# First tiles of a transformer block loaded in quarters and normalised in halves, with later tiles issued by GpSimd between the weight chunks

## The chip, the cores and the metric

The kernel runs on all 8 cores of one Trainium2 chip. The metric is the device time in microseconds of the slowest core; a kernel's time is the median of its runs. Each core works on one half of one sequence and exchanges nothing with the others. The engines are TensorE (PE), VectorE (DVE), ScalarE (ACT), GpSimd (POOL) and SyncE (SP), and 16 DMA engines of the core serve the queues of SP, ACT and GpSimd.

## What is computed

A parallel transformer block over x of 4 x 2048 x 2048: a layernorm, then causal attention with 16 query heads and one shared key and value head, and a gated feed-forward part, both on the same normalised input and both added to x.

```python
xn = _layernorm(x, axis=-1)
q = (xn @ Wq).reshape(4, 2048, 16, 128)
k = xn @ Wk                                  # one head of 128
v = xn @ Wv
attn = softmax(where(causal, q k^T / sqrt(128), -inf))
attention = (attn v).reshape(4, 2048, 2048) @ Wo + bo
gate = einsum('bsd,hd->bsh', xn, w_gate)     # hidden size 8192
up = einsum('bsd,hd->bsh', xn, w_up)
ffn = einsum('bsh,dh->bsd', silu(gate) * up, w_down)
x = x + attention + ffn
```

## The kernel before

A core owns 1024 rows of one sequence (every second one), which are the 8 own tiles 0 to 7 of 128 rows each, and reads the other 1024 rows (tiles 8 to 15) only for keys and values. The own tiles stay in `y_sb` in float32, where the results are added up. The normalised and transposed own rows stay in `xnT` in bfloat16, 16 blocks of 128 features by 1024 rows.

**Work on PE.** The feed-forward part is cut into 16 blocks of 512 hidden features. A block has 16 slots and a down projection. A slot is one group: 16 matmuls of 128 features by 512 rows (half of the own rows, `th` 0 for tiles 0 to 3, `th` 1 for tiles 4 to 7) into one of four PSUM banks, `ring4`. Its weights are one chunk, 128 x 2048 in bfloat16, which arrives by a DMA of GpSimd that casts from float32 and lies in a ring of 8 chunks, `gu_ring`. In block 0 the slots have the order of `FIRST`: slots 0 to 7 are gate and up of four chunk pairs for tiles 0 to 3, with chunks 0 to 7, and slots 8 to 15 are the same chunks for tiles 4 to 7. Behind slots 13 and 15 PE makes the own keys and values (`own_keys_values`, which needs the weights wkv); then comes block 0's down projection (`back("down", 0)`, L554), and the other half's tiles 8 to 15 are normalised within block 1. Query projections, attention scores and the output projection are spread over the later blocks. Everything behind slot 15 has the same order in both kernels.

**A tile's way at the start.** Each step is on another engine and waits by a semaphore:
- SP issues the load of the tile (`sync_program`, L329): tiles 0 to 3 at once, tiles 4 and 5 when chunk 3 has landed, 6 and 7 when chunk 5 has. Each is one DMA of 1 MB with a semaphore of its own (`d_own`).
- DVE takes the moments (`moments`): four `bn_stats` of 512 columns (L714), an aggregate (L717) and the addition of epsilon (L719).
- GpSimd raises to the power -0.5 (`rstd`, L379), DVE makes the shift (`shift`, L723).
- ACT normalises into bfloat16 (`normalise`, L605), 2048 columns in one instruction.
- PE transposes the sixteen 128 x 128 blocks (`transposes`, L434) in two halves of eight, into two PSUM places.
- DVE copies the first half into `xnT` (`xnt_out`, L727), ACT the second (L610).

**Who sets the order.** Each engine's program is a list written out by hand, and an engine takes its instructions strictly in that order. On PE the start is transposes of tiles 0, 1, 2; the half of slot 0 for tiles 0 and 1 (`part`, L489); tile 3; the other half of slot 0; slots 1 to 5 (`group`, L504); tile 4; slot 6; tile 5; slot 7; halves of slots 8 and 9; tiles 6 and 7; their other halves; slots 10 to 15. ACT applies tanh to each gate group and DVE multiplies (`after_group`, L739 and L743), which frees the bank. GpSimd's queue (`gpsimd_program`) has chunks 0 and 1 behind the landing of tile 1, the next chunks between the powers of tiles 1 to 3, then wkv, and the first weights of the down projection (`load_back`). SP begins the loads of the other half when wkv has landed.

## Time and profile before

| what | value |
|---|---|
| median of 3 runs | 1764.97 us (1764.06 to 2065.5) |
| the profiled execution, its own time | 1763.81 us |
| span of its slowest core | 1762.1 us |
| spans of its eight cores | 1759.1 to 1762.1 us |
| mean granted TensorE clock, core 2 | 0.998 |
| PE busy | 1724.3 us, 98% of the span |
| DVE, ACT, POOL busy | 1027.3, 370.1, 128.5 us |
| moved by DMA | 184.23 MB, mean 105 GB/s |

The profile is of one execution, on its slowest core. A time at the start of a row counts from the span's start. A row of the timeline has start, duration, engine, line, operation, the tile written and the tiles read, the shape and the count; in brackets stands how long the engine was idle before it and what ended that. The end of a matmul is modelled, so the next row's start is the better measure of a duration.

### The profile page before, as it was taken

Reading aid. Unit: us, or ns where it says so; the run is one execution under the profiler, and the core shown is the slowest. Engines: PE = TensorE matmul, PEld = TensorE weight load, DVE = VectorE, ACT = ScalarE, POOL = GpSimd, SP = SyncE. Lnnn points to the kernel's source line nnn. Section 1 sums busy time; section 2 is a strip of 40 time slices with the busy share of each in tenths; the row PEclk is TensorE's granted clock in tenths of the full one; section 3 lists DMA queues with packets and bytes.
Section 4 is the critical chain, followed back from the end, with each engine's and each line's share of the span. In section 5 each row is a group of like instructions: output and inputs, shape, how many; then the busy total and the mean of one; then the engine's idle time right before and its main releaser. Section 6 shows DMA issues by size and latency. Waiting matters only on the chain.

```text
span 1761.9 us, 25812 instructions; the slowest of 8 cores (1759.1 to 1762.1 us)
## 1 busy us (share of the span) xinstructions
PE 1724.3 (98%) x8784; PEld 833.9 (47%) x8784; DVE 1027.3 (58%) x1864; ACT 370.1 (21%) x726; POOL 128.5 (7%) x246
## 2 busy tenths in 40 slices
PE   5799999999999999999999999999999999999998
PEld 3455544444444444444444444444444444444443
DVE  3446444666556677467667575577666735555625
ACT  3313303222232211331221314311213110000000
POOL 1110100000000000001000000000000000000100
PEclk9999999999999999999999999999999999999999
DMA  9857455756576576478356574775565655533514
GB/s 208 200 87 154 97 95 74 123 92 103 98 111 112 87 115 106 68 117 136 71 85 116 84 124 80 113 115 97 82 98 99 105 107 96 96 59 61 96 26 191
DMA packets 190445, 184.23 MB, mean 105 GB/s; under 512 B 157808, under 2 KB 157936, under 8 KB 187120
## 3 DMA queue, kind: packets, MB, share of 16 engines
q0 software_dynamic: 32400, 118.50, 42.0%
q1 hardware_dynamic: 157632, 63.99, 17.4%
q8 instruction: 75, 1.23, 0.3%
q14 instruction: 50, 0.41, 0.1%
q10 hardware_dynamic: 288, 0.10, 0.0%
HBM read 254.90 MB, written 8.39 MB: 149 GB/s over the span
## 4 chain that ended last, share of the span: by engine, by line
PE 95%; DMA 3%; DVE 1%; ACT 0%; issue 0%; POOL 0%; SPq 0%; DVEq 0%; ACTq 0%; POOLq 0%
PE ring L504 54%; PE ring L554 31%; PE score L519 4%; PE avps L532 4%; DMA y_sb<-x_own 2%; DMA gu_ring<-wu_l 1%; DVE ln_st L714 1%; PE ring L489 0%; PE score L452 0%; PE score L456 0%; PE score L472 0%; PE score L465 0%; DVE stats L758 0%; ACT probs L655 0%; PE avps L434 0%
## 5 line engine op out<-in xcount | busy, mean ns | idle before, releaser
L504 PE MATMUL ring<-xnT,gu_ring 128*128 128x512 bf16 x4560 | 1020.0, 379 | 0.0
L504 PEld LDWEIGHTS ring<-xnT,gu_ring 128*128 128x128 bf16 x4560 | 444.9, 98 | 516.9 <-issue 1.4
L791 DVE TENSOR_TENSOR y_sb<-y_sb,ring 128x512 f32<-128x512 f32 x640 | 436.1, 687 | 107.6 <-PE ring L554 106.0
L554 PE MATMUL ring<-wd_sb,hact 128*128 128x512 bf16 x2048 | 444.8, 379 | 0.6 <-DVE y_sb L791 0.6
L554 PEld LDWEIGHTS ring<-wd_sb,hact 128*128 128x128 bf16 x2048 | 200.1, 98 | 242.6 <-issue 1.6
L655 ACT ACTIVATE probs<-score,stats 128x1024 bf16<-128x1024 f32 (+2 forms) x192 | 172.0, 896 | 588.6 <-DVE stats L755 588.6
L755 DVE TENSOR_REDUCE stats<-score 128x1 f32<-128x1024 f32 (+3 forms) x128 | 131.1, 1024 | 128.0 <-PE score L519 121.3
L752 DVE TENSOR_TENSOR score<-score,mask_sb 128x256 f32<-128x256 f32 x128 | 55.3, 432 | 197.7 <-PE score L519 197.7
L636 ACT ACTIVATE gated<-ring 128x512 f32<-128x512 f32 x128 | 76.3, 596 | 423.5 <-PE ring L504 418.8
L739 DVE SCALAR_TENSOR_TENSOR gated<-gated,ring 128x512 f32<-128x512 f32 x128 | 87.4, 683 | 124.0 <-ACT gated L636 124.0
L743 DVE SCALAR_TENSOR_TENSOR hact<-gated,ring 128x512 bf16<-128x512 f32 x128 | 87.6, 684 | 96.8 <-PE ring L504 96.2
L554 PE MATMUL ring<-wd_sb,qaT 128*128 128x512 bf16 x512 | 111.2, 379 | 0.0
L519 PE MATMUL score<-kT,qaT 128*128 128x512 bf16 (+1 forms) x320 | 93.5, 357 | 1.9 <-ACT probs L655 1.9
L366 POOL DMA_DIRECT2D gu_ring<-wg_l x64 | 34.3, 536 | 657.2 <-PE ring L504 584.2
L554 PEld LDWEIGHTS ring<-wd_sb,qaT 128*128 128x128 bf16 x512 | 50.1, 98 | 60.4
L532 PE MATMUL avps<-probsT,v_sb 128*128 128x256 bf16 x576 | 73.3, 273 | 0.1
L532 PEld LDWEIGHTS avps<-probsT,v_sb 128*128 128x128 bf16 x576 | 56.1, 98 | 16.6 <-issue 2.7
L758 DVE TENSOR_REDUCE stats<-score 128x1 f32<-128x256 f32 (+3 forms) x64 | 52.8, 825 | 6.6
L374 POOL DMA_DIRECT2D wd_sb<-wd_l x64 | 33.8, 529 | 293.0 <-PE ring L554 293.0
L519 PEld LDWEIGHTS score<-kT,qaT 128*128 128x128 bf16 x320 | 30.0, 98 | 43.3 <-issue 10.7
L366 POOL DMA_DIRECT2D gu_ring<-wu_l x64 | 33.9, 529 | 220.9 <-PE ring L504 176.9
L654 ACT ACTIVATE stats<-stats 128x1 f32<-128x1 f32 x64 | 18.9, 296 | 134.2 <-DVE stats L760 134.2
(64 smaller groups left out, 499.1 us busy)
## 6 DMA issues: line engine op xcount, KB each, us to landing
gu_ring<-wg_l POOLq DMA_DIRECT2D x64, 512.0 KB, 6.5
gu_ring<-wu_l POOLq DMA_DIRECT2D x64, 512.0 KB, 7.6
wd_sb<-wd_l POOLq DMA_DIRECT2D x64, 512.0 KB, 7.3
y_sb<-x_own SPq DMA_DIRECT2D x8, 1024.0 KB, 14.9
probsT<-x_oth SPq DMA_DIRECT2D x8, 1024.0 KB, 6.3
gu_ring<-wq_l POOLq DMA_DIRECT2D x16, 512.0 KB, 5.8
wd_sb<-wo_l POOLq DMA_DIRECT2D x16, 512.0 KB, 7.1
y<-y_sb SPq DMA_DIRECT2D x7, 1024.0 KB, 3.9
```

Of the source, the lines that this page charges most:

```text
L366: E.dma_start(out=gu_ring[:, n % N_CHUNK * 2048:(n % N_CHUNK + 1) * 2048], in_=chunk_src[n]).then_inc(d_gu[n % N_CHUNK], 16)
L504: mm = E.matmul(out, w[:, dc * 128:(dc + 1) * 128], xnT[:, dc * 1024 + th * 512: dc * 1024 + (th + 1) * 512], start=(dc == 0), stop=(dc == ...
L519: mm = E.matmul(score2[:, lo:hi], qa(sub.head, sub.tk), kT[:, sub.key0 + lo: sub.key0 + hi], start=True, stop=True)
L532: mm = E.matmul(avps[:, 0:256], v_sb[:, jt * 128:(jt + 1) * 128], pair_T(pair)[:, jt, :, :], start=(jt == 0), stop=(jt == n - 1))
L554: mm = E.matmul(out, lhs, wd_sb[:, es * 2048 + i * 512: es * 2048 + (i + 1) * 512], start=(i == 0), stop=(i == 3))
L636: E.activation(gated[:, (n - 1) % 2 * 512:((n - 1) % 2 + 1) * 512], ring[k % N_RING], AF.Tanh, scale=0.5).then_inc(a_tanh, 1)
L655: E.activation(prob(sub), score2[:, 0:sub.cols], AF.Exp, bias=negm(sub), accum_out=zsum(sub)).then_inc(a_exp, 1)
L739: E.scalar_tensor_tensor(buf, buf, 1.0, ring[k % N_RING], ALU.add, ALU.mult).then_inc(v_ring, 1)
L743: E.scalar_tensor_tensor(hact[:, hq * 1024 + th * 512: hq * 1024 + (th + 1) * 512], buf, 0.5, ring[k % N_RING], ALU.mult, ALU.mult).then_i ...
L752: E.tensor_add(diagonal, diagonal, mask_sb[:, :]).then_inc(v_mask, 1)
L755: E.reduce_max(negm(sub), score2[:, 0:sub.cols], axis=AX.X, negate=True).then_inc(v_max, 1)
L791: E.tensor_add(ysl, ysl, ring[k % N_RING]).then_inc(v_ring, 1)
```

## The change

Tiles 0 to 3 are loaded by SP in 16 DMAs of 512 columns, each with a semaphore of its own (`d_first`), and DVE waits for each quarter before its `bn_stats` (`quarter`). DVE's list there puts the first quarter of the next tile ahead of the shift and the copy. ACT normalises every tile in two halves of 1024 columns, each with its own increment of `a_xn`, and PE waits for the half that it transposes. Tiles 4 to 7 are no longer SP's: GpSimd issues tile 4 behind chunk 4 and tiles 5, 6 and 7 behind chunk 7 (`load_own`), and wkv behind the power of tile 6 instead of tile 5. On PE slot 1 is split like slot 0, slots 2 to 6 run before tile 4 is transposed, and slots 8 to 11 are done tile by tile in parts of 128 columns. ACT's and DVE's lists follow that.

```diff
         def sync_program(E):
-            for t in range(NT):
-                if t >= 4:
-                    E.wait_ge(d_gu[3 + (t - 4) // 2 * 2], 16)
-                E.dma_start(out=x_tile(t), in_=x_own_d[t * 128:(t + 1) * 128, :]).then_inc(d_own[t], 16)
+            for t in range(4):
+                for i in range(4):
+                    E.dma_start(out=x_tile(t)[:, i * 512:(i + 1) * 512],
+                                in_=x_own_d[t * 128:(t + 1) * 128, i * 512:(i + 1) * 512]).then_inc(d_first[t][i], 16)
             E.wait_ge(d_wkv, 16)
...
+            def load_own(t):
+                E.dma_start(out=x_tile(t), in_=x_own_d[t * 128:(t + 1) * 128, :]).then_inc(d_own[t], 16)
...
             rstd(0)
-            E.wait_ge(d_own[1], 16)
+            E.wait_ge(d_first[1][3], 16)
             load_chunk(0)
             load_chunk(1)
...
             load_chunk(4)
+            load_own(4)
             load_chunk(5)
             load_chunk(6)
             load_chunk(7)
+            for t in range(5, NT):
+                load_own(t)
             rstd(4)
             rstd(5)
+            rstd(6)
             E.dma_start(out=wkv_sb, in_=wkv_d).then_inc(d_wkv, 16)
-            rstd(6)
             rstd(7)
...
             def transposes(t):
-                E.wait_ge(a_xn, t + 1)
                 if t == 0:
                     E.wait_ge(d_const, 32)
                 for half in range(2):
+                    E.wait_ge(a_xn, 2 * t + half + 1)
...
             part(0, 0, 2)
             transposes(3)
+            part(1, 0, 2)
             part(0, 2, 4)
-            for j in range(1, 6):
+            part(1, 2, 4)
+            for j in range(2, 7):
                 group(j)
             transposes(4)
-            group(6)
-            transposes(5)
             group(7)
-            part(8, 4, 6)
-            part(9, 4, 6)
-            transposes(6)
-            transposes(7)
-            part(8, 6, 8)
-            part(9, 6, 8)
-            group(10)
-            group(11)
+            for t in range(4, NT):
+                for j in range(8, 11):
+                    part(j, t, t + 1)
+                if t + 1 < NT:
+                    transposes(t + 1)
+                part(11, t, t + 1)
...
-                E.activation(xn_nat(t), x_tile(t), AF.Identity,
-                             bias=ln(t, 29), scale=ln(t, 28)).then_inc(a_xn, 1)
+                for half in range(2):
+                    E.activation(xn_nat(t)[:, half * 1024:(half + 1) * 1024],
+                                 x_tile(t)[:, half * 1024:(half + 1) * 1024], AF.Identity,
+                                 bias=ln(t, 29), scale=ln(t, 28)).then_inc(a_xn, 1)
...
+            for i in range(4):
+                quarter(0, i)
+            variance(0)
+            quarter(1, 0)
             shift(0)
+            quarter(1, 1)
+            quarter(1, 2)
+            quarter(1, 3)
+            variance(1)
+            for t in range(2, 4):
+                quarter(t, 0)
+                shift(t - 1)
+                xnt_out(t - 2)
+                quarter(t, 1)
+                quarter(t, 2)
+                quarter(t, 3)
+                variance(t)
+            xnt_out(2)
+            shift(3)
             xnt_out(3)
...
+            for j in range(4, 7):
+                after_group(j)
+            xnt_out(4)
             moments(5)
+            after_group(7)
             shift(5)
...
+            for t in range(6, NT):
+                moments(t)
+                xnt_out(t - 1)
+                shift(t)
             xnt_out(7)
```

On PE, from the first half group to slots 10 and 11, the order before is this (`kT` and `v_sb` hold the normalised tiles 2 and 3, then 6 and 7, `probs` the others; `turn`, `avps` and `score` are where transposes go):

```order
L489 MATMUL ring<-xnT,gu_ring 128x256 x16
L434 MATMUL score<-id_sb,v_sb 128x128 x16
L489 MATMUL ring<-xnT,gu_ring 128x256 x16
L504 MATMUL ring<-xnT,gu_ring 128x512 x80
L434 MATMUL turn<-id_sb,probs 128x128 x8
L434 MATMUL avps<-id_sb,probs 128x128 x8
L504 MATMUL ring<-xnT,gu_ring 128x512 x16
L434 MATMUL score<-id_sb,probs 128x128 x16
L504 MATMUL ring<-xnT,gu_ring 128x512 x16
L489 MATMUL ring<-xnT,gu_ring 128x256 x32
```

And from the same first half group now:

```order
L498 MATMUL ring<-xnT,gu_ring 128x256 x16
L443 MATMUL score<-id_sb,v_sb 128x128 x16
L498 MATMUL ring<-xnT,gu_ring 128x256 x48
L513 MATMUL ring<-xnT,gu_ring 128x512 x80
L443 MATMUL turn<-id_sb,probs 128x128 x8
L443 MATMUL avps<-id_sb,probs 128x128 x8
L513 MATMUL ring<-xnT,gu_ring 128x512 x16
L498 MATMUL ring<-xnT,gu_ring 128x128 x48
L443 MATMUL score<-id_sb,probs 128x128 x16
L498 MATMUL ring<-xnT,gu_ring 128x128 x64
```

Three half groups stand together behind tile 3, the five full groups are slots 2 to 6 instead of 1 to 5, and tile 5 (`score<-id_sb,probs`) comes behind three quarter groups on tile 4.

On GpSimd, from the first chunk to wkv, with the semaphores waited for, before:

```order
L366 DMA gu_ring<-wg_l 128x2048 [waits d_own1]
L366 DMA gu_ring<-wu_l 128x2048
L379 TENSOR_TENSOR ln_st<-ln_st,half_c 128x1 [waits v_eps]
...
L366 DMA gu_ring<-wg_l 128x2048
L366 DMA gu_ring<-wu_l 128x2048
L366 DMA gu_ring<-wg_l 128x2048
L366 DMA gu_ring<-wu_l 128x2048
L379 TENSOR_TENSOR ln_st<-ln_st,half_c 128x1 [waits v_eps] x2
L398 DMA qaT<-wkv_l 128x4096
```

and now:

```order
L368 DMA gu_ring<-wg_l 128x2048 [waits d_first1_3]
L368 DMA gu_ring<-wu_l 128x2048
L385 TENSOR_TENSOR ln_st<-ln_st,half_c 128x1 [waits v_eps]
...
L368 DMA gu_ring<-wg_l 128x2048
L373 DMA y_sb<-x_own 128x2048
L368 DMA gu_ring<-wu_l 128x2048
L368 DMA gu_ring<-wg_l 128x2048
L368 DMA gu_ring<-wu_l 128x2048
L373 DMA y_sb<-x_own 128x2048 x3
L385 TENSOR_TENSOR ln_st<-ln_st,half_c 128x1 [waits v_eps] x3
L408 DMA qaT<-wkv_l 128x4096
```

Tile 4 stands between chunks 4 and 5, tiles 5 to 7 behind chunk 7, and wkv one power later (x3 instead of x2). SP's list loses the four loads that waited for chunks 3 and 5.

## Rows read from the trace of the kernel before

**Rows 1.** The page: PE's busy tenths in 40 slices; the chain by engine.
```profile
PE   5799999999999999999999999999999999999998
...
PE 95%; DMA 3%; DVE 1%; ACT 0%; issue 0%; POOL 0%; SPq 0%; DVEq 0%; ACTq 0%; POOLq 0%
```

**Rows 2.** Timeline of PE, 0 to 140 us (columns as told above).
```profile
15.80 1.01 PE L434 MATMUL turn<-id_sb,probs 128*128 128x128 bf16 x8 [15.80 <-ACT probs L605]
...
26.11 3.37 PE L489 MATMUL ring<-xnT,gu_ring 128*128 128x256 bf16 x16
...
31.62 1.91 PE L489 MATMUL ring<-xnT,gu_ring 128*128 128x256 bf16 x16 [1.25 <-ACT xnT L610]
...
56.75 1.05 PE L434 MATMUL score<-id_sb,probs 128*128 128x128 bf16 x16 [1.61 <-ACT probs L605]
...
65.45 5.32 PE L489 MATMUL ring<-xnT,gu_ring 128*128 128x256 bf16 x32 [4.19 <-DVE xnT L727]
...
73.82 3.65 PE L489 MATMUL ring<-xnT,gu_ring 128*128 128x256 bf16 x32 [1.27 <-ACT xnT L610]
...
112.09 27.79 PE L554 MATMUL ring<-wd_sb,hact 128*128 128x512 bf16 x128
```

**Rows 3.** The chain that ended last, in order of time: start, duration, what.
```profile
1.07 8.06 DMA y_sb<-x_own
...
21.42 10.67 DMA gu_ring<-wu_l
...
77.48 13.81 PE ring L504 x64
...
94.74 3.57 PE score L472 x64
```

**Rows 4.** SP's x_own loads (ns of issue, first and last issue): all; tile 3; tiles 6, 7.
```profile
L329 SPq DMA_DIRECT2D y_sb<-x_own x8: 328/420/1288, 1.1 to 40.2; - x8
...
L329 SPq DMA_DIRECT2D y_sb<-x_own x1: 1288/1288/1288, 2.5 to 2.5; - x1
...
DMA to landing us min/median/max: 17.7/17.7/17.7
...
DMA to landing us min/median/max: 14.0/15.1/16.2
```

**Rows 5.** GpSimd's loads of chunk 0 and of wkv, us from issue to landing.
```profile
gu_ring<-wg_l POOLq DMA_DIRECT2D x1, 512.0 KB, 9.3
...
qaT<-wkv_l POOLq DMA_DIRECT2D x1, 1024.0 KB, 12.0
```

**Rows 6.** Stretches: busy us of each engine; at the end PEclk, DMA share, GB/s.
```profile
2.00:20.00 18.00, 1.86 (x16) 1.63 (x16) 8.97 (x19) 5.75 (x5) 2.88 (x5) 1.00 0.97 261
20.00:56.00 36.00, 31.31 (x192) 18.25 (x192) 16.47 (x36) 13.34 (x11) 5.42 (x10) 1.00 0.99 222
...
60.00:70.00 10.00, 5.81 (x33) 3.93 (x32) 4.78 (x10) 4.46 (x4) 2.67 (x5) 0.83 0.67 110
```

**Rows 7.** Timelines of DVE (tile 5's moments and shift) and of ACT (tile 3).
```profile
49.98 2.48 DVE L714 BATCH_NORM_STATS2 ln_st<-y_sb 128x6 f32<-128x512 f32 x4 [1.39 <-DMA y_sb<-x_own]
...
53.88 0.21 DVE L723 TENSOR_SCALAR ln_st<-ln_st 128x1 f32<-128x1 f32 x1 [0.80 <-POOL ln_st L379]
...
26.47 2.09 ACT L605 ACTIVATE v_sb<-y_sb,ln_st 128x2048 bf16<-128x2048 f32 x1 [1.39 <-DVE ln_st L723]
```

**Rows 8.** Timeline of POOL: the issues of chunk 0 and of wkv.
```profile
13.12 0.69 POOL L366 DMA_DIRECT2D gu_ring<-wg_l  x1
...
53.73 0.58 POOL L398 DMA_DIRECT2D qaT<-wkv_l  x1
```

**Rows 9.** The end: stretches with full output tiles, with 256 KB pieces; their landing.
```profile
1740.00:1753.00 13.00, 13.00 (x62) 5.86 (x60) 10.37 (x16) 0.00 (x0) 0.00 (x0) 1.00 0.78 323
...
1757.00:1759.00 2.00, 0.00 (x0) 0.00 (x0) 0.00 (x0) 0.00 (x0) 0.00 (x0) 1.00 1.05 374
...
y<-y_sb SPq DMA_DIRECT2D x4, 256.0 KB, 3.7
```

More of the change, by code:

```diff
@@ L297, in build_nc @@
         d_const, d_bo, d_wkv = sem("d_const"), sem("d_bo"), sem("d_wkv")
-        d_own = [sem(f"d_own{t}") for t in range(NT)]
+        d_own = {t: sem(f"d_own{t}") for t in range(4, NT)}
+        d_first = [[sem(f"d_first{t}_{i}") for i in range(4)] for t in range(4)]
         d_oth = [sem("d_oth0"), sem("d_oth1")]
@@ L677, in scalar_program @@
             after_group(4)
-            normalise(5)
+            after_group(6)
             xnt_out(4)
-            normalise(6)
-            after_group(6)
-            xnt_out(5)
-            normalise(7)
-            xnt_out(6)
-            xnt_out(7)
+            for t in range(5, NT):
+                normalise(t)
+                xnt_out(t)
             after_group(8)
@@ L710, in vector_program, with quarter, variance @@
         def vector_program(E):
+            def quarter(t, i):
+                E.wait_ge(d_first[t][i], 16)
+                bn = E.bn_stats(ln(t, i * 6, 6), x_tile(t)[:, i * 512:(i + 1) * 512])
+                if i == 3:
+                    bn.then_inc(v_st, 1)
+            def variance(t):
+                E.wait_ge(v_st, t + 1)
+                E.bn_aggr(ln(t, 25, 2), ln(t, 0, 24)).then_inc(v_agg, 1)
+                E.wait_ge(v_agg, t + 1)
+                E.tensor_scalar_add(ln(t, 27), ln(t, 26), 1.0e-5).then_inc(v_eps, 1)
             def moments(t):
@@ L803, in after_slot @@
                     bias(C.bias_at[j])
-            moments(0)
+            for i in range(4):
+                quarter(0, i)
+            variance(0)
+            quarter(1, 0)
             shift(0)
-            for t in range(3):
-                moments(t + 1)
-                xnt_out(t)
-                shift(t + 1)
+            quarter(1, 1)
[9 more added lines that the diff above has]
+                quarter(t, 3)
+                variance(t)
+            xnt_out(2)
+            shift(3)
             xnt_out(3)
```

19 lines of the change are left out of this document (2 added, 17 removed).

## The prediction

> **What bounds the kernel now.** I read the page first: the chain that ended last is PE for 95% and DMA for 3%, and PE's slices are at 9 tenths from the third on, at 5 and 7 before [rows 1]. So almost nothing is left to win but at the start. Then PE's own timeline there [rows 2]: it does nothing until 15.80, and block 0's down projection (L554) begins at 112.09. The program behind that point is unchanged and bound by PE, so what the start saves is kept to the end.
>
> What PE has to do before 112.09: a full group of 16 matmuls of 512 columns takes 3.45 us (four in 13.81), 64 matmuls of 128 columns 3.57, hence 0.89 for the sixteen transposes of a tile, and 3.45 + 3.57 = 7.02 for a pair of own keys and values [rows 3]. From 26.11, where the first half group begins, there are 16 groups (55.2), the transposes of tiles 3 to 7 (4.5) and two pairs (14.0): 73.7 us in 86.0. The 12.3 that are over stand in rows 2: four waits of 1.25, 1.61, 4.19 and 1.27 (8.3 in all); the first half group, 3.37 instead of half of 3.45; and the two halves at 65.45, 5.32 instead of 3.45. The ten microseconds of that last stretch have a granted clock of 0.83, others 1.00 [rows 6]: behind 4.19 us of idleness PE ran for some time at 1.2 instead of 2.4 GHz, at a price of 1.9.
>
> Next, who is waited for. The chain in order of time [rows 3] goes through the load of tile 0 (8.06) and of weight chunk 3 (issued at 21.42, landed at 32.1); for tile 5's load DVE stands until 49.98 [rows 7]. The DMA engines have a share of 0.97 from 2 to 20 us and 0.99 from 20 to 56 [rows 6], so they are the real limit, and what can be changed is in which order they serve. Tile 3, issued at 2.5, lands 17.7 later, at 20.2 [rows 4]. Chunk 0, issued at 13.12 [rows 8], takes 9.3 [rows 5] and lands at 22.4. From chunk 3 on, SP's queue and GpSimd's are served side by side, so tiles 4 and 5 hold up chunks 5 to 7. Tile 7, issued at 40.2, lands 16.2 later, at 56.4 [rows 4]. Between 32.1 and 56.4 four chunks and four tiles land, 1 MB each in HBM (a chunk becomes 512 KB on the way): 3.04 us each.
>
> **The change, part by part.**
>
> *Quarters of tiles 0 to 3.* The bytes stay, 4 DMAs become 16. At the median of 0.42 an issue [rows 4] they cost SP 6.7 us, and it has nothing else then. DVE now needs only the last quarter's statistics behind the landing, 0.62 instead of 2.48 [rows 7]: 1.9 us earlier for tile 0. The rate of the quarters is not in the trace. Bounds: the last output pieces, 256 KB in rows of 2 KB, move at 374 GB/s with a share of 1.05, the full output tiles before them at 323 with 0.78 [rows 9], so 14% less for the same busy time: at worst 2.5 us over the 18 up to tile 3. At best nothing, since the loads run at 261 GB/s here [rows 6], below either. I take nothing, as for the full tiles. The Trainium skill ("DMA: Bandwidth & Descriptors", Rules for kernel authors) asks for 1 MiB or more per DMA, and its fit gives each transfer about 2.0 us on top of its bytes; sixteen quarters one behind another would take some 40 us, as an estimate from that page. In this trace tile 0 takes 8.06 [rows 3] and the fourth 17.7 from nearly the same issue [rows 4], so such fixed times overlap in a queue.
>
> *Halves of the normalisation.* ACT's 2.09 for 2048 columns [rows 7] becomes two of about 1.1, and PE's first eight transposes start one of them earlier. Together tile 0's transposes come at about 13 instead of 15.80. It costs ACT 0.1 to 0.2 a tile, beside idle time.
>
> *DVE's new order.* The first quarter of the next tile lies where DVE waited 0.80 for GpSimd's power [rows 7]. Tile 3's xn is then normalised by 24.6, 4.4 behind its landing, instead of 28.6.
>
> *What begins first.* PE's first half group needs tiles 0 and 1 transposed and copied (about 21.6 now) and chunk 0. GpSimd issues chunk 0 once tile 1 has landed, as before, so it lands at about 22.4 and is the last. The half group begins there instead of at 26.11: **3.7 us**.
>
> *Order on PE.* The parts of slots 0 and 1 do the same matmuls in 256 columns, half of 3.45 each: nothing. Slots 8 to 11 go tile by tile in 128 columns: 0.893 for 16 against a quarter of 3.45, 0.863. Sixteen times 0.03 is **a loss of 0.5**.
>
> *Tiles 4 to 7 in GpSimd's queue.* An issue costs GpSimd 0.6 or 0.7 [rows 8]; four more shift nothing, as its next work, tile 4's power, is wanted only at 41. It is now one queue, served in order. From chunk 3 at 32.1 by steps of 3.04: chunk 4 at 35.1, tile 4 at 38.2, chunks 5, 6, 7 at 41.2, 44.3, 47.3, tiles 5, 6, 7 at 50.3, 53.4, 56.4. PE, counted on from 22.4 with the first half group still slow: half group to 25.8, transposes of tile 3 to 26.7, three half groups to 31.9, slots 2 to 6 to 35.3, 38.8, 42.2, 45.7, 49.1, tile 4's transposes to 50.0, slot 7 to 53.5, tile 4's parts of slots 8 to 10 to 56.2. Every chunk is there in time; the closest is chunk 5 (41.2, wanted at 42.2). DVE begins tile 5's moments at 50.3. As with the old tile 5 it takes 3.9 from there to the shift (49.98 to 53.88) [rows 7], then come ACT's halves, ended at 55.7 and 56.8. So PE waits 0.2 there, and some 0.1 or 0.2 in each of the next tiles, where DVE needs 4.1 and PE 4.5 a tile; it is through slot 11 at about 71. With four groups and two pairs (27.9) the down projection begins at 98.9 by this count. The waits of 8.3 become 0.6, and without one of 4.19 the slow stretch of 1.9 goes too.
>
> The Trainium skill ("DMA: Bandwidth & Descriptors", SWDGE vs HWDGE vs iDMA) wants plain transfers on SP or ACT, as GpSimd writes its descriptors into SBUF by software, where DVE can lock it out; by the rule the four issues would be longer than SP's. In the trace GpSimd's issues of a chunk and of wkv take 0.69 and 0.58 [rows 8], SP's 0.42 [rows 4]: some 0.2 more each, all of it beside idle time of GpSimd.
>
> *Moved behind.* Wkv is issued after tile 6's power, at about 58.3 instead of 53.73 [rows 8], and took 12.0 [rows 5]: 70.3, wanted by PE at about 78. The first tile of the other half is issued then; at 17.7, the slowest load above, it is there at 88, wanted by DVE behind slot 13, at 79. DVE would stand 9 us, but PE next needs it for a bank in the down projection, at 98.9, so this is covered.
>
> **The sum.** 3.7 + 8.3 + 1.9 - 0.5 - 0.6 = 12.8. I take off 0.8 for hand-overs between engines that the count leaves out: 12.0. The profiled execution took 1763.8 us (its span 1762.1), so 1751.8. It lies 1.2 under the median of the runs, 1764.97, from which I get **1753.0**. Own range 1749 (no wait left, chunk 0 half a microsecond earlier, the clock up sooner) to 1756 (the 2.5 of slower quarters).
>
> **The rivals.**
>
> *The single queue is slower than two.* Tiles 0 to 3 landed 3.7 apart (9.1 to 20.2), not 3.04. At 3.7 a megabyte chunk 5 comes at 43.2 (1.0 late), tile 5 at 54.3 and tile 7 at 61.7. From there moments, shift, halves, transposes, copy and parts take 12.5 and the rest 27.9: 102.1 instead of 98.9, and with chunk 0 to 3 late by up to 1.4 as well, a gain of 7 to 9: 1757. For it: GpSimd's queue serves alone in the trace for a short stretch only. Against it: there chunks 0 to 3 land in 9.7 us, 3.2 each.
>
> *The start is no earlier, and the waits move.* If the quarters are 14% slower, PE starts 2.5 later, and if each of tiles 5 to 7 also waits for its load as now, most of the 8.3 come back: 1 us gained, 1764. Against it: chunk 0's landing, not the tiles', is what ends last, and DVE now has a quarter less to do behind each landing.
>
> *Slower: each quarter pays its own latency.* The 256 KB output pieces took 3.7 from issue to landing [rows 9]; sixteen in a row are 59, and tile 3 would land at 60 instead of 20.2. Behind that landing stand 4.4 to its transposes, 70.3 of PE's work and about 1 of waits: the down projection at 136, 24 us later, 1789. It decides from a landing of tile 3 at 36 on. Against it: the fixed times of the full tiles overlap, above.
>
> *It does nothing, as the DMA engines bind anyway.* They are full up to 56 us either way. But the work that PE does behind the last landing would have to stay what it is now, 56 us; the new order leaves under 43 behind tile 7.
>
> **How the numbers follow.** Forecast 0.73, single queue slower 0.15, waits that move (or nothing at all) 0.07, slower 0.05. The range may leave out 2 in 10: 1748 to 1760 holds the forecast with room for my count, and the second case. 2% is 35 us, about what a measurement of this kernel can tell from no change; no case reaches it but a worse form of the slower one: 0.01 faster, 0.97 within, 0.02 slower.
>
> **What would show it.** In the new profile: tile 0's transposes at 13, the first half group at 22.4, slots 2 to 6 without a wait, tile 5 landed near 50 and tile 7 near 56, no granted clock under 1.00 between 30 and 100 us, and the down projection at about 100. I am wrong if tile 3 lands well behind 20.2, if chunk 5 is waited for, if tiles 5 to 7 make PE wait more than 1 us, or if PE stands in the down projection for a bank.

## The result, and the profile after

| what | before | after |
|---|---|---|
| median of the runs | 1764.97 us | 1758.37 us |
| ratio, 95% interval | | 0.9968 [0.9957, 0.9978] |
| the profiled execution | 1763.81 us | 1761.7 us |
| spans of its eight cores | 1759.1 to 1762.1 us | 1753.2 to 1760.2 us |

The change gains 6.6 us by these medians, 5.6 by the ratio; 12.0 were forecast. The two medians are over all nine executions of each kernel, in two and three of which a die ran slowly at a lower granted clock; without those they are 1764.6 and 1758.3, and the ratio and all times further below leave such executions out. The profiled execution has one late core, 7, at 1760.2 us, where the slowest core of the other five stands at 1756.6 to 1756.8. Its spans spread over 7 us instead of 3:

```profile
core 3: 1753.2 us, clock 0.999
...
core 7: 1760.2 us, clock 0.997
```

PE's timeline on core 7, the slowest, answers to [rows 2] (same columns):

```profile
14.65 1.01 PE L443 MATMUL turn<-id_sb,probs 128*128 128x128 bf16 x8 [14.65 <-ACT probs L613]
...
22.64 1.01 PE L443 MATMUL turn<-id_sb,kT 128*128 128x128 bf16 x8 [2.01 <-ACT kT L613]
...
25.43 2.84 PE L498 MATMUL ring<-xnT,gu_ring 128*128 128x256 bf16 x16 [0.65 <-DMA gu_ring<-wg_l]
31.53 2.14 PE L443 MATMUL score<-id_sb,v_sb 128*128 128x128 bf16 x16 [3.26 <-ACT v_sb L613]
33.46 7.43 PE L498 MATMUL ring<-xnT,gu_ring 128*128 128x256 bf16 x48
40.73 17.43 PE L513 MATMUL ring<-xnT,gu_ring 128*128 128x512 bf16 x80
...
65.97 0.61 PE L443 MATMUL score<-id_sb,probs 128*128 128x128 bf16 x8 [0.78 <-ACT probs L613]
67.13 0.61 PE L443 MATMUL score<-id_sb,probs 128*128 128x128 bf16 x8 [0.56 <-ACT probs L613]
...
68.99 2.84 PE L498 MATMUL ring<-xnT,gu_ring 128*128 128x128 bf16 x48 [0.35 <-ACT xnT L619]
...
74.28 2.17 PE L498 MATMUL ring<-xnT,gu_ring 128*128 128x128 bf16 x36 [0.67 <-ACT xnT L619]
77.12 0.83 PE L498 MATMUL ring<-xnT,gu_ring 128*128 128x128 bf16 x12 [0.66 <-issue]
```

Slots 2 to 6 (x80) run without a wait, as forecast. The other steps are late: the first half group at 25.43 instead of 22.4, 3.26 us of idleness before tile 3, and behind tile 4 a wait of 0.35 to 0.8 at nearly every step. Block 0's down projection begins at 111.5 here and at 103.9 on core 3.

Why tile 3 is late, in SP's loads, DVE's timeline and the chain in order of time:

```profile
L330 SPq DMA_DIRECT2D y_sb<-x_own x16: 395/430/3943, 1.1 to 13.3; - x16
...
DMA to landing us min/median/max: 3.2/7.0/14.2
```
```profile
27.58 0.69 DVE L720 BATCH_NORM_STATS2 ln_st<-y_sb 128x6 f32<-128x512 f32 x1 [4.74 <-DMA y_sb<-x_own]
```
```profile
4.66 3.94 SPq L330
...
13.26 14.23 DMA y_sb<-x_own
```

The last quarter of tile 3 lands at 27.5, where the full tile landed at 20.2 [rows 4]; one issue of SP took 3.94 us instead of 0.43, and the last was made at 13.26 instead of 2.5. The stretches, against [rows 6]:

```profile
2.00:20.00 18.00, 3.42 (x29) 2.74 (x30) 10.02 (x22) 6.76 (x7) 2.88 (x5) 1.00 0.96 237
20.00:56.00 36.00, 29.85 (x173) 18.20 (x172) 12.46 (x25) 11.96 (x13) 6.45 (x12) 0.91 1.03 212
```

At nearly the same share of busy DMA engines 237 GB/s move instead of 261 (means over the eight cores: 242 instead of 263), and PE's clock, 1.00 before, is at 0.91 in the second stretch: behind the 3.26 us of idleness the three half groups take 7.27 us (33.46 to 40.73) instead of the 5.24 of core 3. Single cores say little here, so the comparisons below use means over the eight cores of each profiled execution (landings and starts in us; waits: PE's idle time over 0.1 us between the first half group and the down projection; work: what else lies between them; each value is rounded by itself):

| kernel | tile 3 | chunk 0 | chunk 7 | tile 5 | tile 7 | first half group | waits | work | down projection |
|---|---|---|---|---|---|---|---|---|---|
| before | 20.0 | 22.2 | 52.3 | 49.6 | 56.8 | 25.2 | 8.7 | 77.9 | 111.7 |
| after | 24.0 | 24.8 | 50.3 | 53.7 | 59.4 | 25.1 | 4.1 | 77.7 | 106.9 |
| e1_full_tiles | 19.4 | 21.6 | 46.4 | 50.4 | 55.7 | 24.1 | 3.1 | 76.7 | 104.0 |
| e5_full_loop | 19.4 | 21.5 | 46.4 | 49.7 | 55.7 | 24.1 | 0.9 | 76.4 | 101.4 |
| e12_copy_and_part_first | 19.1 | 21.4 | 46.5 | 50.3 | 55.8 | 21.8 | 1.5 | 78.1 | 101.3 |

From the down projection on, each takes the same 1649.0 to 1649.5 us. The mean start of the down projection comes 4.9 us earlier than before, 0.1 by the start, 4.6 by waits, 0.2 by work. No run takes the new order on PE apart from the halves of the normalisation, so the 4.6 belong to both together.

### The profile page after: what moved, and what is told of

It is laid out like the page before. It is cut to its first block, busy times and chain, and to the rows that moved or that the text cites. A ratio compares the mean times of both kernels' runs of the same rounds, so it can differ in the third digit from the quotient of the medians.

```text
span 1760.2 us, 26244 instructions; the slowest of 8 cores (1753.2 to 1760.2 us)
## 1 busy us (share of the span) xinstructions
PE 1726.5 (98%) x8960; PEld 841.4 (48%) x8960; DVE 1027.7 (58%) x1864; ACT 374.3 (21%) x742; POOL 130.5 (7%) x250
## 4 chain that ended last, share of the span: by engine, by line
PE 96%; DVE 1%; ACT 1%; DMA 1%; SPq 1%; issue 1%; DVEq 0%; POOL 0%; ACTq 0%; POOLq 0%
PE ring L513 54%; PE ring L563 31%; PE score L528 4%; PE avps L541 4%; PE ring L498 1%; DMA y_sb<-x_own 1%; SPq L330 1%; PE score L461 0%; PE score L465 0%; PE score L481 0%; PE score L474 0%; DVE stats L774 0%; ACT probs L664 0%; PE avps L443 0%; PE turn L443 0%
## 5 line engine op out<-in xcount | busy, mean ns | idle before, releaser
L513 PE MATMUL ring<-xnT,gu_ring 128*128 128x512 bf16 x4512 | 1009.4, 379 | 0.0
L513 PEld LDWEIGHTS ring<-xnT,gu_ring 128*128 128x128 bf16 x4512 | 440.4, 98 | 511.3 <-issue 1.0
L807 DVE TENSOR_TENSOR y_sb<-y_sb,ring 128x512 f32<-128x512 f32 x640 | 436.0, 687 | 107.2 <-PE ring L563 105.9
L771 DVE TENSOR_REDUCE stats<-score 128x1 f32<-128x1024 f32 (+3 forms) x128 | 131.1, 1024 | 128.7 <-PE score L528 122.0
```

Source lines behind the costliest of these rows:

```text
L513: mm = E.matmul(out, w[:, dc * 128:(dc + 1) * 128], xnT[:, dc * 1024 + th * 512: dc * 1024 + (th + 1) * 512], start=(dc == 0), stop=(dc == ...
L771: E.reduce_max(negm(sub), score2[:, 0:sub.cols], axis=AX.X, negate=True).then_inc(v_max, 1)
L807: E.tensor_add(ysl, ysl, ring[k % N_RING]).then_inc(v_ring, 1)
```

## Experiments

Line numbers of rows are those of each kernel, a few off those above. Times are medians; ratios are to the kernel before, run on the same chip. Not all runs shared a chip, and the kernel before varied by up to 1.5 us between the groups of runs, so steps under 2 us are read from the mean start of the down projection first.

| kernel | us | ratio [95%] | down projection, mean (range) |
|---|---|---|---|
| e1_full_tiles | 1755.7 | 0.9956 [0.9941, 0.9970] | 104.0 (102.7 to 105.1) |
| e2_half_tiles | 1756.1 | 0.9962 [0.9948, 0.9976] | 103.3 (101.6 to 105.8) |
| e3_before_quarters | 1765.9 | 1.0014 [1.0005, 1.0024] | 113.5 (111.7 to 114.6) |
| e4_loop_order | 1760.4 | 0.9981 [0.9971, 0.9991] | 105.9 (100.7 to 109.6) |
| e5_full_loop | 1753.1 | 0.9945 [0.9932, 0.9958] | 101.4 (100.5 to 101.8) |
| e6_own_on_sp | 1760.0 | 0.9981 [0.9971, 0.9990] | 106.9 (103.3 to 110.1) |
| e7_quiet | 1755.2 | 0.9957 [0.9943, 0.9971] | 103.6 (102.7 to 104.2) |
| e8_half_stats | 1755.5 | 0.9972 [0.9946, 0.9998] | 103.3 (101.1 to 105.2) |
| e9_full_loop_sp | 1753.7 | 0.9947 [0.9933, 0.9960] | 102.0 (101.1 to 102.7) |
| e10_full_loop_quiet | 1753.1 | 0.9942 [0.9927, 0.9957] | 101.2 (100.6 to 102.0) |
| e11_part_first | 1758.4 | 0.9970 [0.9959, 0.9982] | 106.7 (105.5 to 108.1) |
| e12_copy_and_part_first | 1753.4 | 0.9941 [0.9927, 0.9954] | 101.3 (100.0 to 102.7) |
| e13_copy_first | 1754.0 | 0.9945 [0.9931, 0.9958] | 101.6 (100.5 to 103.0) |

### The quarters: e1, e2, e3

e1 and e2 are the changed kernel with tiles 0 to 3 in one DMA each (rows of 8 KB), or in two (4 KB); DVE waits for those. e3 is the kernel before with quarters alone.

```diff
-                for i in range(4):
-                    E.dma_start(out=x_tile(t)[:, i * 512:(i + 1) * 512],
-                                in_=x_own_d[t * 128:(t + 1) * 128, i * 512:(i + 1) * 512]).then_inc(d_first[t][i], 16)
+                E.dma_start(out=x_tile(t), in_=x_own_d[t * 128:(t + 1) * 128, :]).then_inc(d_first[t][0], 16)
```

> The changed kernel, with tiles 0 to 3 loaded again in one DMA each; all the rest of the change stays. Theory S (small rows: the 2 KB rows of the quarters take longer per byte and get a smaller share of the DMA engines beside the chunks, so all later loads are some 3 us behind): tile 3 lands at about 20 instead of 21.7 to 27.5, chunk 4 at 34.5 to 35.5 instead of 37 to 38.5, the first half group begins at 22.5 to 23.5 instead of 24.5 to 25.8, the down projection at 101.5 to 103.5 on every core, and the time is 1754 to 1756, 3 to 5 under the changed kernel; the core that was last (111.5) loses most. Theory L (the loss is in the hand-overs of the tile loop and in the order, not in the loads): chunk 4 still lands at 37 to 38, since the order of the queues sets it, the down projection moves by under 1, time 1757 to 1759, or 1 to 2 more, as DVE has its first statistics later.

> The changed kernel, with tiles 0 to 3 in two DMAs of 1024 columns each (rows of 4 KB). Theory S: between the two others, chunk 4 lands at about 36, the down projection at 102.5 to 105, time 1755 to 1757. Theory L: as the changed kernel, 1757 to 1759.

> The kernel before, with only the loads of tiles 0 to 3 in quarters (DVE waits for each quarter, its order is the old one). Theory S: tile 3 lands 2 to 6 later, chunk 0 1.5 to 3 later than 22.4, chunks 1 to 7 and tiles 4 to 7 3 later, so the down projection begins 2 to 3.5 later than before: 1767 to 1769, slower than before. Theory L: the quarters cost nothing, DVE is 1.9 earlier with tile 0, and the time is 1763 to 1765.

Full tiles bring tile 3 from 24.0 back to 19.4 and every later load with it, 3 to 4 us earlier; the down projection begins 2.9 us earlier and the time is 2.7 lower (2.1 by the ratios). That is a little less than expected: the half group (24.1) and the down projection lie behind the ranges given. On the old kernel quarters alone cost 1.8 us at the down projection and 2.3 in time, also less than expected but clear of the interval. So the quarters are a loss of 2 to 3 us inside a change that gains 6. The same stretch of e1 (its core 6):

```profile
2.00:20.00 18.00, 3.18 (x26) 2.50 (x27) 9.35 (x20) 6.52 (x7) 2.88 (x5) 1.00 0.95 265
```

265 GB/s (mean over the cores 268). Halves lie between at the landings: tile 3 lands at 19.0 to 23.5 instead of 18.4 to 20.0. The mean down projection is even 0.6 earlier than e1's, and the time, which the slowest core sets, is 0.4 higher.

Two things change with the quarters, and no run parts them: the rows are 2 KB instead of 8, and SP issues the last load at 9.4 to 13.3 us instead of 2.5, when chunk 0 is already near. The lower rate alone, 242 against 263 GB/s over 18 us, is 1.5 of the 4.0 us that tile 3 is later. And the long issue of core 7 is no single accident: in each of the four kernels with quarters (changed kernel, e3, e4, e6) one core of the eight has such an issue, 3.94, 4.05, 2.74 and 3.28 us, begun at 4.3 to 4.7 us. With full tiles none is over 1.31, in ten kernels.

### What holds up the first half group: e8, then e11, e12 and e13

Even with chunk 0 there at 21.6, e1 begins at 24.1. I first took DVE's pace for the cause. e8 is e1 with the moments of tiles 0 to 3 from their first 1024 columns only (two `bn_stats` a tile instead of four: half of the statistics is left out).

> Full tiles, with the moments of tiles 0 to 3 taken from the first 1024 of their 2048 columns alone (half of the statistics is left out). Theory D (DVE's own pace, some 4 us a tile, holds up tile 2's transposes, which stand ahead of the first half group on PE, so that the group begins at 24 although chunk 0 is there at 21.5): the group begins at 22 to 22.8, the down projection 1.2 to 2 earlier than 103.9, time 1754 to 1755. Rival (the landings of the tiles set the pace): the group still begins at 23.5 to 24.

The half group moved by 0.6 us, to 23.5, the down projection by 0.6, and the time by 0.2, so theory D fell. With half of the statistics gone only 0.6 of the 2.5 us between chunk 0's landing and the half group came back: DVE's pace is a part of it and not the main one. Next I laid it to PE's order, with tile 2's transposes ahead of the half group. e11 is e5 (below) with the two exchanged:

```diff
-            transposes(2)
             part(0, 0, 2)
+            transposes(2)
```

> The kernel of e5_full_loop with one change on PE: the first half group of slot 0 (tiles 0 and 1) stands ahead of tile 2's transposes instead of behind them. Theory T (the first half group begins at 24.1 and not at chunk 0's landing, 21 to 22, because tile 2's transposes stand ahead of it): it begins within 0.3 of chunk 0's landing, 21.1 to 22.3; tile 2's transposes follow at about 25.4 and take 1 instead of 2 us, and as 2 us of work move into idle time while 0.9 come back, the down projection begins 0.8 to 1.4 earlier, at a mean of 100.0 to 100.6, and the time is 1751.7 to 1752.5. Rival (the start is paced by the tiles anyway: the half group is begun early, but tile 3's transposes, behind tile 2's copy, or later tile 5's load, 49 to 50, take it back): the first half group at 21.1 to 22.3 as well, but new waits of PE of 1 us or more up to 60, down projection at 101 to 101.8, 1752.7 to 1753.5.

Both theories fell. The half group began at 24.0 all the same, the down projection came 5.3 us later (106.7) and the time rose by as much. PE's and ACT's timelines of core 7, where chunk 0 is there at 20.8, show why:

```profile
23.42 3.57 PE L496 MATMUL ring<-xnT,gu_ring 128*128 128x256 bf16 x16 [3.93 <-ACT xnT L619]
```
```profile
20.01 2.37 ACT L613 ACTIVATE kT<-y_sb,ln_st 128x1024 bf16<-128x1024 f32 x2 [0.78 <-DVE ln_st L739]
22.29 0.99 ACT L619 COPY xnT<-score 128x1024 bf16<-128x1024 bf16 x1
...
28.86 2.37 ACT L613 ACTIVATE v_sb<-y_sb,ln_st 128x1024 bf16<-128x1024 f32 x2 [5.58 <-DVE ln_st L739]
```

PE waits for ACT's copy of tile 1 (x1 at 22.29), which stands in ACT's list behind tile 2's normalisation (`normalise(t + 1)` ahead of `xnt_out(t)`). And with tile 2 transposed later, DVE's copy of it, ahead of tile 3's shift, keeps tile 3's normalisation until 28.86. Of the 5.3 us, 2.3 are waits; the rest is work that PE did more slowly behind them, with a granted clock of 0.96 from 20 to 60 us on seven of the eight cores (1.00 on all cores of e5). e12 has both mended, with e11's order on PE; e13 has them with e5's.

```diff
-            for t in range(3):
-                normalise(t + 1)
-                xnt_out(t)
-            xnt_out(3)
+            normalise(1)
+            xnt_out(0)
+            xnt_out(1)
+            normalise(2)
+            normalise(3)
+            xnt_out(2)
+            xnt_out(3)
...
-            xnt_out(2)
             shift(3)
+            xnt_out(2)
             xnt_out(3)
```

> The kernel of e11_part_first (first half group ahead of tile 2's transposes on PE) with two more moves: on ACT the copy of tile 1's transposes stands ahead of tile 2's normalisation (and that of tile 2 behind tile 3's normalisation), and on DVE the shift of tile 3 ahead of the copy of tile 2. In e11 the first half group waited 3.9 to 4.7 us for ACT's copy of tile 1, which stood behind tile 2's normalisation (core 7: copy 22.29 to 23.3, half group at 23.42), and tile 3's normalisation stood behind DVE's copy of tile 2. Theory A (that place in ACT's list, and not PE's, keeps the first half group from chunk 0's landing): it begins at 21.1 to 22.6, within 0.3 of the landing of chunk 0; tile 3's transposes without a wait over 0.5; down projection at a mean of 100.2 to 101.0 against 101.4 in e5; time 1752 to 1753. Rival (the tiles pace it further on): the half group begins then as well, but PE waits 1 us or more for ACT before tile 3's transposes or slot 1, down projection at 101.2 to 103, 1753 to 1755.

> The kernel of e5_full_loop with the moves on ACT and DVE of e12_copy_and_part_first, but PE's order as in e5: tile 2's transposes ahead of the first half group. Theory A with PE's order as the second gate: tile 2's normalisation begins 0.5 later (behind the copy), its transposes end at 24.3 to 24.6, and the first half group begins there, at a mean of 24.3 to 24.8, so nothing is won: down projection at 101.4 to 102, 1753 to 1754. Rival (only ACT's place counts): the half group begins at 23.5 or earlier and the down projection at 100.9 or earlier.

Now the half group stands at chunk 0's landing (e12, core 7):

```profile
22.35 3.37 PE L496 MATMUL ring<-xnT,gu_ring 128*128 128x256 bf16 x16 [1.75 <-DMA gu_ring<-wg_l]
```

Its mean start is 21.8 in e12, 24.4 in e13 and 24.0 in e11: ACT's list and PE's each hold it to 24 alone, and only both together let it go. But nothing was kept; the down projection begins at 101.3 (e5: 101.4). Of the 2.3 us, 0.9 are tile 2's transposes, which ran in idle time and now stand behind; 0.5 are new waits, for tile 3's normalisation and, on five cores, for DVE in the tile loop, which begins tile 5's moments only at its landing, as on core 0 (DVE's timeline, then PE's):

```profile
50.54 2.47 DVE L736 BATCH_NORM_STATS2 ln_st<-y_sb 128x6 f32<-128x512 f32 x4 [3.35 <-DMA y_sb<-x_own]
```
```profile
59.95 1.95 PE L496 MATMUL ring<-xnT,gu_ring 128*128 128x128 bf16 x32 [0.78 <-DVE xnT L746]
```

Most of the remaining 0.8 lies in the same transposes: those of tiles 2 and 3 take 2.4 us of work in the mean, where tile 3's alone take 0.96 in e5, so 0.5 more than twice that; why they are slower there is open. The rival of e12 gave the right numbers, but not for its reason: no core waits more than 0.53 us for ACT before tile 3's transposes. What took the gain back is in the main work that had been hidden in idle time.

### The hand-overs of the tile loop: e4, e5

In the loop over tiles 4 to 7 the next tile's transposes stand behind three of a tile's four parts. e4 puts those of tiles 6 and 7 behind two.

```diff
-                for j in range(8, 11):
+                late = 11 if t == 4 else 10
+                for j in range(8, late):
                     part(j, t, t + 1)
                 if t + 1 < NT:
                     transposes(t + 1)
-                part(11, t, t + 1)
+                for j in range(late, 12):
+                    part(j, t, t + 1)
```

> The changed kernel, but for tiles 5 and 6 PE transposes the next tile behind two parts instead of three, so that two parts instead of one cover the copy out of PSUM. Theory S: it saves only the waits seen there, 0.66 and 0.35: down projection 0.8 to 1.1 earlier on each core, time 1757 to 1758. Theory L: the hand-overs of the loop are the larger part of what is missing: 2 to 3 earlier, time 1755 to 1756. If PE instead waits for ACT's halves in front of the transposes, nothing is saved.

The mean waits for ACT in the loop fell from 2.8 to 1.6 and the mean down projection came 1.0 earlier, as theory S had it, but with the quarters still in, the cores spread over 9 us there, and the time was 2.0 higher, against both theories. It decides nothing by itself. So e5 takes it together with full tiles and one move on DVE, tile 5's moments ahead of the copy of tile 4 and of slot 6's products:

```diff
-            for j in range(4, 7):
+            for j in range(4, 6):
                 after_group(j)
-            xnt_out(4)
             moments(5)
-            after_group(7)
+            xnt_out(4)
             shift(5)
+            for j in range(6, 8):
+                after_group(j)
```

> Tiles 0 to 3 in one DMA each, the tile loop of the last experiment (next tile's transposes behind two parts for tiles 5 and 6), and on DVE tile 5's moments ahead of the multiplication of slot 6 and of the copy of tile 4. Theory H (with the loads early, the order on DVE and the hand-overs are what PE waits for): the waits of 0.78 and 0.52 in front of tile 5's transposes go, and those of 0.66 and 0.35 in the loop; down projection 2 to 2.5 earlier than with full tiles alone (mean 103.9), at 101 to 102, time 1752.5 to 1754. Rival (tile 5's load, landed at 50 to 51, is what DVE would wait for, so that the copy of tile 4 comes late and PE waits in front of the parts instead): no change from 1755.7 within 1.

This gives nearly as much as the full tiles did: the mean down projection comes 2.6 us before e1's, at 101.4, with the eight cores within 1.3 us of each other, and the time is 1753.1 us, 2.6 under e1. How much of it the loop gives and how much the move on DVE was not run apart. PE's loop there (core 7) shows two waits up to tile 6, where the changed kernel had four and then two stops more:

```profile
57.51 1.06 PE L441 MATMUL score<-id_sb,probs 128*128 128x128 bf16 x16
58.41 1.06 PE L496 MATMUL ring<-xnT,gu_ring 128*128 128x128 bf16 x16
59.82 1.95 PE L496 MATMUL ring<-xnT,gu_ring 128*128 128x128 bf16 x32 [0.35 <-ACT xnT L619]
...
62.66 0.61 PE L441 MATMUL avps<-id_sb,kT 128*128 128x128 bf16 x8 [0.45 <-ACT kT L613]
63.10 3.74 PE L496 MATMUL ring<-xnT,gu_ring 128*128 128x128 bf16 x64
```

and the moments of tile 5, which DVE began only behind tile 4's copy (first fence, the changed kernel's core 7, 6.4 us behind the tile's landing at 53.8; on the other seven 0.1 to 2.5), now begin at the landing (second, e5):

```profile
59.62 0.68 DVE L743 COPY xnT<-turn 128x1024 bf16<-128x1024 bf16 x1
60.22 2.46 DVE L733 BATCH_NORM_STATS2 ln_st<-y_sb 128x6 f32<-128x512 f32 x4
```
```profile
49.43 2.47 DVE L733 BATCH_NORM_STATS2 ln_st<-y_sb 128x6 f32<-128x512 f32 x4 [1.37 <-DMA y_sb<-x_own]
```

### The queue of tiles 4 to 7: e6, e9

Both put these loads back on SP at the old gates, e6 in the changed kernel, e9 in e5.

```diff
+            for t in range(4, NT):
+                E.wait_ge(d_gu[3 + (t - 4) // 2 * 2], 16)
+                E.dma_start(out=x_tile(t), in_=x_own_d[t * 128:(t + 1) * 128, :]).then_inc(d_own[t], 16)
             E.wait_ge(d_wkv, 16)
...
-            load_own(4)
...
-            for t in range(5, NT):
-                load_own(t)
```

> The changed kernel with tiles 4 to 7 issued by SP again, at the old gates (chunks 3 and 5). Theory Q (one queue serves in the order in which PE needs the loads, which is worth most of the gain): chunks 6 and 7 land at 48 to 50 and 54 to 56 instead of 47 and 50, slots 6 and 7 wait for them 3 to 5 us, the down projection comes 2 to 5 later than 106.9, time 1760 to 1763. Rival (the gain is from the order on PE and DVE, and the queue does not matter): within 1 of the changed kernel.

> The kernel of e5_full_loop, but tiles 4 to 7 are issued by SP again, at the old gates (chunk 3 and chunk 5 landed), as in e6_own_on_sp. In e6 the move was not seen at the down projection (mean start 106.9 both ways), but there PE was late for other reasons, by some 5 us against e5. Theory Q (the single queue is worth something once PE is early enough to ask for chunks 5 to 7 in time): served side by side with tiles 4 to 7, chunk 7 lands at 49 to 52 instead of 46, PE waits 1 to 3 us for chunks 6 or 7, the down projection begins at a mean of 102.5 to 104.5 instead of 101.4, and the time is 1754.5 to 1756.5. Rival (the queue of tiles 4 to 7 is worth nothing here either, since chunks and tiles together end at the same time): waits for chunks under 0.5, down projection at 101 to 102, 1752.5 to 1754.

Chunk 7 lands at 51.5 in e9 instead of 46.4, and tile 5 at 48.9 instead of 49.7, but PE wants the chunk only at about 51.5 and waits 0.24 us for it in the mean; the down projection is 0.6 later and the time 0.6 higher, within the intervals. In e6 the mean down projection does not move, the time is 1.7 higher (2.3 by the ratios, whose intervals touch). So the single queue is worth at most 0.6 us with early tiles, which is within the noise, and some 2 us in the changed kernel if the time is to be believed against the mean start. Theory Q fell in both.

### A pause without a wait: e7, e10

On four of eight cores of the changed kernel PE stops for 0.66 to 1.49 us inside the loop with nothing that it waits for; in e1 on three. Core 3 of e1:

```profile
66.74 2.17 PE L496 MATMUL ring<-xnT,gu_ring 128*128 128x128 bf16 x36 [0.66 <-ACT xnT L617]
70.67 0.83 PE L496 MATMUL ring<-xnT,gu_ring 128*128 128x128 bf16 x12 [1.76 <-issue]
```

It comes where DMA engines are full again with down-projection weights, and ends 1.2 to 1.6 us behind the end of a 16 KB packet of PE's instruction queue. e7 is e1 with wkv right behind tile 7, and those weights and the other half's tiles only when PE has done 12 groups; e10 is the same in e5.

```diff
             for t in range(5, NT):
                 load_own(t)
+            E.dma_start(out=wkv_sb, in_=wkv_d).then_inc(d_wkv, 16)
...
             rstd(6)
-            E.dma_start(out=wkv_sb, in_=wkv_d).then_inc(d_wkv, 16)
             rstd(7)
+            E.wait_ge(p_ring, 12)
...
             E.wait_ge(d_wkv, 16)
+            E.wait_ge(p_ring, 12)
```

> Full tiles, with wkv issued right behind tile 7, and with the first weights of the down projection and the first tiles of the other half issued only when slot 11 is done, so that the DMA engines are idle from some 63 to 76 us. Theory F (the pause of 0.2 to 1.9 us in the tile loop that nothing releases is PE's program, fetched by a DMA of its own that waits behind wkv and the others): none of the 8 cores shows such a pause, the spread of the down projection over the cores shrinks from 2.4 to under 1.5, its mean falls by 0.4 (103.5), time 1754.5 to 1755.5. Rival (the pause is PE's own, from many short matmuls): it stays on 3 or 4 of 8 cores with the same length.

> The kernel of e5_full_loop with the quiet stretch of e7_quiet: wkv issued right behind tile 7, the first weights of the down projection and the other half's first tiles only when PE has finished 12 ring groups. Theory F (PE's pauses without a wait come from its instruction packets behind a full set of DMA queues): no pause of that kind on any core before the down projection; e5 shows few (sum of all of PE's idle time behind the first half group 0.8 to 1.5), so the mean start of the down projection goes from 101.4 to 100.9 to 101.4 and the time to 1752.3 to 1753.3. Rival (the quiet stretch costs as much as it saves, since wkv now lands among chunk 7 and tiles 5 to 7, or the other half's tiles come late): tiles 5 to 7 0.5 to 2 later, down projection over 101.8, or the same start and a time over 1754 by a wait of PE in block 0's down projection or block 1.

The pause is on no core of e7 or e10. The stretches of core 0, changed kernel (one pause of 1.30 us, ended at 72.81) and e7, differ in the DMA share, 0.97 against 0.00:

```profile
70.00:73.00 3.00, 1.70 (x31) 1.58 (x29) 0.00 (x0) 1.46 (x2) 0.00 (x0) 1.00 0.97 116
```
```profile
70.00:73.00 3.00, 2.65 (x48) 2.50 (x46) 0.69 (x1) 1.01 (x1) 0.00 (x0) 1.00 0.00 0
```

The gain is small: 0.4 us at the mean down projection from e1 to e7 and 0.2 from e5 to e10, 0.5 and 0.0 in the time (nothing by the ratios of e1 and e7).

These two runs do not show that full DMA engines are enough for a pause. e9 has the weights where e5 has them, and on none of its eight cores does PE pause, at a share of 0.98 to 1.04. Its core 1:

```profile
66.00:76.00 10.00, 10.00 (x158) 9.00 (x155) 3.44 (x5) 4.34 (x5) 0.91 (x2) 1.00 0.99 142
```

What all traces together show is sharper. Behind the first half group there are 32 such pauses in the changed kernel and nine of the others, and all of them stand at one of two places in PE's instruction stream: behind 952 to 957 recorded matmuls and weight loads, or behind 1207 to 1211, some 255 further on, whatever the order of the slots (some records are missing from a trace). In the changed kernel and e1 that is behind 36 of the 48 matmuls of one row, as in the last two rows of core 7 further up and in those of core 3 here. Each pause ends 1.24 to 1.63 us behind the end of a 16 KB packet of that queue. At the first place the packet has ended 3.1 to 7.1 us before PE is there in e9 and 5.1 to 6.9 in e7, and PE goes on. So the pause belongs to the fetch of PE's instructions: it comes where a packet is late at a fixed place. That full DMA engines make the packet late rests on e7, where it was early on all eight cores; in e9 they did not. Four other stops without a wait, of 0.17 to 0.20 us, stand elsewhere and have no such packet just before them.

## Why the prediction was right in direction and wrong in size

The direction, the wide range (1748 to 1760) and "within 2%" held. The size did not, 5.6 to 6.6 us instead of 12.0, and neither did the prediction's own range, 1749 to 1756. Two steps failed: the quarters' loads, taken as costing nothing, cost 2.9 us; and the path of each engine's list was not followed to what stands ahead of the next instruction that is wanted, which held the first half group and made new waits. The gain at the down projection by the terms of the sum, as means over eight cores:

| term | forecast | after | e1 | e5 | e12 |
|---|---|---|---|---|---|
| first half group earlier | 3.7 | 0.1 | 1.0 | 1.1 | 3.4 |
| waits: 8.3 gone, 0.6 left | 7.7 | 4.6 | 5.6 | 7.8 | 7.2 |
| slow clock gone, 128 columns | 1.4 | 0.2 | 1.2 | 1.5 | -0.2 |
| sum | 12.8 | 4.9 | 7.8 | 10.3 | 10.4 |

Of the 7.9 us that are missing, full tiles bring back 2.9 and the loop with DVE's order 2.6; the last 2.4 are the start of the first half group.

- **Quarters, taken as nothing.** The step that failed first. The range's bound of 2.5 us by the output pieces was the right row, and the value should have stood at it or above: 2.9 us, by e1. Tile 3 itself landed 4.0 us later in the mean, past the bound. The prediction counted 6.7 us of issues on SP and went on as if they delayed no load. It acts twice: tile 3 and chunk 0 are late at once, and on core 7 the long wait for tile 3 brings the slow clock back. My argument, that the full tiles ran below either rate, compared a mean of a mixed stretch with peaks. The Trainium skill ("DMA: Bandwidth & Descriptors", Rules for kernel authors) asks for 1 MiB or more per DMA; e1 agrees with that, at 265 GB/s against 237 with pieces of 256 KB, though the 40 us of its fixed times did not come; the fit behind them is one that the page gives for GpSimd's DMAs, and SP issued the quarters.
- **The first half group at 22.4: 3.7 us, measured 0.1.** Three things stood in the way, one behind the other: chunk 0 landed at 24.8, not 22.4, with the quarters; ACT's copy of tile 1 stands behind tile 2's normalisation; and tile 2's transposes stand ahead on PE. I named tiles 0 and 1 and chunk 0 as all that the half group needs ("about 21.6 now") and left tile 2 out, whose transposes stand ahead of it in PE's list; they ended at about 24. The trace showed the pace of early transposes, eight in 1.01 us at the start [rows 2], where I counted 0.89 for sixteen. And 0.9 of the 3.7 was never there: 26.11 was the slowest core's, the mean before was 25.2. e12 shows also that the term would not have been kept: what had run in idle time comes behind it.
- **Waits of 8.3 to 0.6: measured 8.7 to 4.1.** The old waits went, as forecast. New ones came at the hand-overs. I let DVE begin tile 5's moments at its landing, but its list has the copy of tile 4 first, which PE makes possible only behind slot 6 (in e1, where tile 5 is there at 50.3 on core 0, they begin at 52.46); and of ACT's two steps a tile (copy, then normalise) one part of 0.9 us on PE does not cover a copy of 1.0. 2.8 of the 4.1 that were left are such waits for ACT in the loop over tiles 4 to 7, where the prediction allowed 0.6 and another 0.8 for hand-overs in all. e5 mends the order in both places and reaches the forecast for this term, 0.9 left.
- **Slow clock and 128 columns: 1.4, measured 0.2, and 1.5 in e5.** The size was right; the changed kernel lost it again, most on core 7 (a granted clock of 0.91 from 20 to 56 us, 79.5 us of work against 76.7 to 78.2 on the others).
- **The loads by steps of 3.04 us.** Chunk 7 was forecast at 47.3, tile 5 at 50.3, tile 7 at 56.4; the changed kernel has 50.3, 53.7 and 59.4, and e1 46.4, 50.4 and 55.7. The step was right for full tiles, and the rival of a slower single queue was not the cause: the lateness came with the quarters. In e9 two queues gained nothing.
- **Moved behind.** Wkv and the other half came later, PE never waited for them, and the tail is unchanged. As forecast.
- **The rivals.** The first gave nearly the measured time (1757), for a reason that e9 and e1 exclude. "The start is no earlier" was half true: the start did not move, but only part of the waits came back.

What stays open: why the transposes of e12 are slower behind the half group; whether the short rows or the late issues make the quarters dear; and why one core in eight has an issue of 2.7 to 4.1 us with quarters, where the other issues of quarters took 0.4 to 1.9.

## What to carry to other kernels

When a wait is removed, walk each engine's list for what stands ahead of the next instruction that is wanted, ACT's and DVE's as well as PE's: a start was held by two lists at 24 us, and mending PE's alone (e11) cost 5 us, ACT's and DVE's alone (e13) gave nothing. Price smaller transfers by the nearest row for pieces of that size, not by the mean of a stretch, and count when the last of them is issued, above all where they share the DMA engines with others. Take the terms from the mean over the cores, as the slowest core's row contains its own bad luck, and expect the time to follow the slowest: in the profiled executions full tiles brought the spread of the cores at the down projection from 7.6 to 2.4 us, and e5 to 1.3. A stop of PE that nothing in the program explains is worth placing by its instruction count: if it falls at the same count in other orders of the program, look for the packets of the instruction queue.

The best kernels of this study (e5, e10, e12) stand at 1753.1 to 1753.4 us: the change with full tiles and a mended loop, at the time forecast for the change itself, though the kernel before ran at 1763.1 to 1763.6 beside them, so that their gain is about 10 us.

## What the runs showed of the hardware

- Quarters of a 1 MB tile (2 KB a row) beside GpSimd's chunk loads moved 237 GB/s at a DMA share of 0.96 (core 7), full tiles 265 at 0.95 (core 6 of e1); the means over eight cores are 242 and 268. The chunks passed them: on core 7 the last quarter, issued at 13.26, landed at 27.5, and chunk 0, issued at 14.9, at 25.1.
- With sixteen quarters in a row one core in eight had an issue of 2.7 to 4.1 us on SP, in four kernels of four; with full tiles none was over 1.31 us.
- PE paused 0.16 to 1.9 us without any wait, 32 times, always behind 952 to 957 or 1207 to 1211 recorded instructions and 1.24 to 1.63 us behind the end of a packet of 16,384 bytes of its instruction queue; where the packet had ended 3.1 us or more before the first of these places it did not pause, whether the DMA engines were full (e9) or empty (e7). The Trainium skill ("Runtime: NRT & Kernel Launch", Instruction fetch mechanics) has each engine fetch its instructions in 16 KiB blocks of 256 over a DMA queue of its own, and has this mostly hidden. The trace agrees on the size of the packets and, with places some 255 apart, on the count; hidden it is not always, as with 1.76 us on core 3 of e1.
